# Who widens the kept counts, one or two accumulators, and the order of work between stages, in a graph network kernel

### What does this kernel compute?

```python
h = jnp.maximum(_layernorm(x, axis=-1), 0.0)
x = x + _L0_gnn_ref(h, edge_index, edge_attr_4, edge_attr_32, ...)   # messages, summed by destination
h = jnp.maximum(_layernorm(x, axis=-1), 0.0)

def _mean_aggregate(x, src, dst, num_nodes):
    summed = jax.ops.segment_sum(x[src], dst, num_segments=num_nodes)
    deg = jax.ops.segment_sum(jnp.ones((src.shape[0],), x.dtype), dst, num_segments=num_nodes)
    return summed / jnp.maximum(deg, 1.0)[:, None]

def _sage_conv(x, src, dst, W_l, b, W_r):
    agg = _mean_aggregate(x, src, dst, x.shape[0])
    return agg @ W_l + b + x @ W_r

h1 = jax.nn.relu(_sage_conv(h, src, dst, W1_l, b1, W1_r))
return x + _sage_conv(h1, src, dst, W2_l, b2, W2_r)
```

### Which lines change?

ScalarE widens all five pieces of a unit; before, VectorE widened piece 2. VectorE adds even windows into `acc` and odd ones into a new `acc_odd`, and an add waits for the add two before it. A pass adds `acc_odd` to `acc` at the end of each of the two stages. In the prologue the scaling of `si` and the split of the bias stand earlier on VectorE, and TensorE's products with `si` stand ahead of its waits for the weights and the bias. Between the aggregations the new features are copied and split piece by piece, from other banks, with 64 columns for a block instead of 128, and the residual is added after that.

```diff
@@ gpsimd
                 if ph == 1:
                     gps.memset(batch_src[:, :], 0).then_inc(cleared, 1)
+                    gps.memset(acc_odd[:, :], 0.0)
                     pool.wait_ge(sums_turned[0], BLOCKS // TURNED)
                 else:
+                    pool.wait_ge(merged[0], -(-NODES // CHUNK))
+                    gps.memset(acc_odd[:, :], 0.0)
                     pool.wait_ge(sage1_summed, -(-NODES // CHUNK))
@@ scalar
-            ACT_PIECES = [p for p in range(PIECES) if p != 2]
+            ACT_PIECES = list(range(PIECES))
@@ tensor
-            pe.wait_ge(w2_ready, 1)
-            pe.wait_ge(bias_in, 2 * PARTS * 16)
             pe.wait_ge(h_t_ready[0], 1)
...
             last.then_inc(si_summed, 1)
+            pe.wait_ge(w2_ready, 1)
+            pe.wait_ge(bias_in, 2 * PARTS * 16)
...
-                            if p == 2:
-                                pe.wait_ge(dve_pieces[ph - 1], u + 1)
-                            else:
-                                pe.wait_ge(act_pieces[ph - 1], u * (PIECES - 1) + (p + 1 if p < 2 else p))
+                            pe.wait_ge(act_pieces[ph - 1], u * PIECES + (p + 1))
...
                         for b in range(BLOCKS):
-                            last = nc.tensor.matmul(psum[:TILE, b // 4, (b % 4) * 128:(b % 4 + 1) * 128],
-                                                    of_block(h1_t, b), sage2[:, :], start=True, stop=True)
-                            if b % 4 == 3 or b == BLOCKS - 1:
+                            at = b % PIECE * 2 * FEAT
+                            last = nc.tensor.matmul(psum[:TILE, Y_BANK + b // PIECE, at:at + 2 * FEAT],
+                                                    of_block(h1_t, b), sage2[:, 0:2 * FEAT], start=True, stop=True)
+                            if b % PIECE == PIECE - 1:
                                 last.then_inc(y_summed, 1)
-                        pe.wait_ge(y_left, 1)
                     else:
-                        pe.wait_ge(late_added[1], (UNITS - BEFORE) * ADDS)
+                        pe.wait_ge(merged[1], -(-NODES // CHUNK))
                         turn_sums(1)
@@ vector
+            dve.wait_ge(par_in, PAR_IN)
+            vec.tensor_scalar(si[:, :], si[:, :], float(SI_SCALE), None, ALU.mult).then_inc(si_scaled, 1)
+            dve.wait_ge(w2_ready, 1)
+            for k in range(PARTS):
+                vec.tensor_copy(bias_parts[:, k, :], bias_left[:, :]).then_inc(bias_split, 1)
...
             dve.wait_ge(graph_in, GRAPH_IN)
             vec.tensor_copy(src_f[:, :], src_all.bitcast(I32))
...
-                    if ph == 2:
-                        dve.wait_ge(y_ready, 1)
                     for p in range(PIECES):
                         a, z = p * PIECE, (p + 1) * PIECE
+                        if ph == 2:
+                            got = psum[:TILE, Y_BANK + p, 0:PIECE * 2 * FEAT].rearrange("p (b f) -> p b f", f=2 * FEAT)
+                            dve.wait_ge(y_summed, p + 1)
+                            vec.tensor_copy(h[:, a:z, :], got[:, :, 0:FEAT]).then_inc(y_ready, 1)
+                            dve.wait_ge(y_ready, p + 1)
                         done(vec.tensor_copy(top[:, a:z, :], h[:, a:z, :]))
...
-                            dve.wait_ge(sem_of[ph - 1], before + m)
-                        elif m:
-                            dve.wait_ge(sem_of[ph - 1], m)
-                        to = acc[0:rows, bass.ds(at, w)]
+                            dve.wait_ge(sem_of[ph - 1], before + max(m - 1, 0))
+                        elif m > 1:
+                            dve.wait_ge(sem_of[ph - 1], m - 1)
+                        to = (acc, acc_odd)[m % 2][0:rows, bass.ds(at, w)]
                         vec.tensor_tensor(to, to, windows[0:rows, g, off:off + w], ALU.add
                                           ).then_inc(sem_of[ph - 1], 1)
...
-                        if not (known and u in (BEFORE, UNITS - 1)):
-                            widen(u + 1, True)
                         words = [unit_place(u, g) for g in range(UNIT)]
...
-                        widen(BEFORE + 1, True)
                         over_batches(dve, n_pass, batch, move)
...
                     dve.wait_ge(late_added[ph - 1], (UNITS - BEFORE) * ADDS)
+                    for a in range(0, NODES, CHUNK):
+                        z = min(a + CHUNK, NODES)
+                        vec.tensor_tensor(acc[0:ROWS, a:z], acc[0:ROWS, a:z], acc_odd[:, a:z], ALU.add
+                                          ).then_inc(merged[ph - 1], 1)
```

More of the change, by code:

```diff
@@ L60 @@
 BEFORE = 12
+Y_BANK = 3
 BATCH = GROUPS - KEPT
@@ L210, in gnn @@
         inv_deg = sb("inv_deg", [ROWS, NODES])
+        acc_odd = sb("acc_odd", [ROWS, ACC])
         h1_t = sb("h1_t", [HID1, NODES])
@@ L297, in gnn @@
         act_pieces = [sem(f"act_pieces{ph}") for ph in (1, 2)]
-        dve_pieces = [sem(f"dve_pieces{ph}") for ph in (1, 2)]
         parts_ready = [sem(f"parts_ready{ph}") for ph in (1, 2)]
@@ L310, in gnn @@
         moved = [sem(f"moved{ph}") for ph in (1, 2)]
+        merged = [sem(f"merged{ph}") for ph in (1, 2)]
         ef_in = [sem(f"ef_in{s}") for s in range(2)]
@@ L705, in _, with unit @@
                     std_and_table(1)
-                def unit(u, c, again, ph=ph, widen=widen):
+                def unit(u, c, again, ph=ph):
                     if ph == 2 or again or c:
@@ L720, in _ @@
                     last.then_inc(h1_ready, 1)
-                    act.wait_ge(y_ready, 1)
+                    act.wait_ge(y_ready, PIECES)
                     act.dma_start(tables[2].rearrange("(p b) f -> p b f", b=BLOCKS), h[:, :, :]
@@ L753, in turn_sums @@
                         last.then_inc(sums_turned[k], 1)
-            turn_needs = {5: ADDS, 6: 2 * ADDS}
+            turn_needs = {3: 1, 5: ADDS, 6: 2 * ADDS}
             turn_h(0)
@@ L873, in sum_batch @@
                         pe.wait_ge(batch_hot_ready[ph - 1], nb)
+                        if ph == 2:
+                            pe.wait_ge(y_left, 1)
                         for g in range(BATCH):
@@ L978, in _ @@
             vec.tensor_copy(more_passes[:, :], span_f[:, :]).then_inc(span_ready, 1)
+            dve.wait_ge(par_in, PAR_IN)
[3 more added lines that the diff above has]
+                vec.tensor_copy(bias_parts[:, k, :], bias_left[:, :]).then_inc(bias_split, 1)
+                dve.wait_ge(bias_split, 2 * k + 1)
+                if k + 1 < PARTS:
+                    vec.tensor_tensor(bias_left[:, :], bias_left[:, :], bias_parts[:, k, :],
+                                      ALU.subtract).then_inc(bias_split, 1)
+                    dve.wait_ge(bias_split, 2 * k + 2)
             dve.wait_ge(graph_in, GRAPH_IN)
@@ L1003, in _ @@
             done(last)
-            dve.wait_ge(par_in, PAR_IN)
-            vec.tensor_scalar(si[:, :], si[:, :], float(SI_SCALE), None, ALU.mult).then_inc(si_scaled, 1)
             dve.wait_ge(filled, 1)
@@ L1014, in _ @@
             done(vec.tensor_copy(steps_row[:, :], steps_f[:, :]))
[L1015 to L1022, removed]
             dve.wait_ge(si_summed, 1)
@@ L1158, in _ @@
                     over_groups(dve, n_pass, lead, messages, end, place_windows)
+                    dve.wait_ge(counts_kept, n_pass * (KEPT * NQ))
                     for k in range(BLOCKS // TURNED):
@@ L1185, in _ @@
                                           ).then_inc(parts_ready[ph - 1], 1)
[L1187 to L1192, removed]
                     def placed(at):
@@ L1222, in add_window @@
                         if before is not None:
-                            dve.wait_ge(sem_of[ph - 1], before + m)
-                        elif m:
-                            dve.wait_ge(sem_of[ph - 1], m)
-                        to = acc[0:rows, bass.ds(at, w)]
+                            dve.wait_ge(sem_of[ph - 1], before + max(m - 1, 0))
+                        elif m > 1:
+                            dve.wait_ge(sem_of[ph - 1], m - 1)
+                        to = (acc, acc_odd)[m % 2][0:rows, bass.ds(at, w)]
                         vec.tensor_tensor(to, to, windows[0:rows, g, off:off + w], ALU.add
                                           ).then_inc(sem_of[ph - 1], 1)
-                    dve.wait_ge(counts_kept, n_pass * (KEPT * NQ))
-                    widen(0, False)
+                    if ph == 2:
+                        for p in range(PIECES):
+                            a, z = p * PIECE, (p + 1) * PIECE
+                            got = psum[:TILE, Y_BANK + p, 0:PIECE * 2 * FEAT].rearrange("p (b f) -> p b f", f=2 * FEAT)
+                            last = vec.tensor_tensor(x[:, a:z, :], x[:, a:z, :], got[:, :, FEAT:2 * FEAT], ALU.add)
+                        last.then_inc(y_left, 1)
                     vec.tensor_copy(rel[:, :, :], rel0[:, :, :])
@@ L1251, in _, with unit @@
                     batch_adds = dve.snap(n_pass * (BATCHES * HALVES * ADDS))
```

(8 more changed lines are left out.)

### What does the profiler show before the change?

The page is one execution under the profiler, slowest core; times in us unless marked ns, Lnnn a source line. Parts: engine busy times, 40 slices in busy tenths (PEclk is TensorE's granted clock), DMA queues, the critical chain, the costliest instruction groups (busy, mean ns, idle before and its releaser), DMA issues.

```text
span 1053.0 us, 19183 instructions
## 1 busy us (share of the span) xinstructions
PE 651.4 (62%) x3836; PEld 412.8 (39%) x3837; DVE 755.4 (72%) x1962; ACT 588.1 (56%) x1440; POOL 541.3 (51%) x566
## 2 busy tenths in 40 slices
PE   2568778788777878777877845453542556453512
PEld 1434444444444444444444543232331434232402
DVE  6289999999999999999999976433323363334233
ACT  2068887878877887877885424544421265354200
POOL 2367777777777777777777714750000137600000
PEclk9588998988999898999898756666665666666665
DMA  3011111111111111111111102000000000000000
GB/s 105 13 28 26 27 25 24 24 25 24 25 25 21 25 24 24 25 24 25 25 26 27 22 2 69 14 12 0 0 1 1 1 21 14 13 0 0 2 0 16
DMA packets 27943, 21.12 MB, mean 20 GB/s; under 512 B 12490, under 2 KB 26965, under 8 KB 27800
## 3 DMA queue, kind: packets, MB, share of 16 engines
q0 software_dynamic: 16800, 8.64, 5.5%
q1 hardware_dynamic: 9724, 10.17, 3.9%
q10 hardware_dynamic: 1372, 1.82, 0.6%
HBM read 18.96 MB, written 1.61 MB: 20 GB/s over the span
## 4 chain that ended last, share of the span: by engine, by line
DVE 51%; issue 22%; DVEq 17%; PE 8%; DMA 1%; SPq 0%; ACT 0%; ACTq 0%
DVE column_hot L1123 9%; DVE prod L1089 9%; DVE acc L1227 8%; DVE prod L1087 6%; DVEq L1227 6%; DVEq L1201 4%; PE psum L865 3%; DVE piece L1191 2%; DVE msg L1099 2%; DVEq L1212 2%; DVE dprod L1061 2%; DVE prod L1085 2%; DVE acc L1054 1%; DVE factors L1070 1%; DVEq L1123 1%
## 5 line engine op out<-in xcount | busy, mean ns | idle before, releaser
L498 POOL DMA_INDIRECT gath<-table,src_slot x425 | 435.5, 1025 | 165.1 <-issue 125.3
L865 PE MATMUL psum<-piece,parts 125*128 125x260 bf16 x750 | 147.1, 381 | 187.0 <-DVE piece L1191 172.5
L1227 DVE TENSOR_TENSOR acc<-acc,psum 96x20 f32 (+3 forms) x510 | 85.8, 168 | 224.0 <-DVE acc L1227 127.5
L685 ACT CAST piece<-adjacency 128x1300 bf16 (+1 forms) x120 | 144.4, 1271 | 138.1 <-PE psum L865 137.9
L865 PEld LDWEIGHTS psum<-piece,parts 125*128 125x128 bf16 x750 | 97.6, 134 | 235.6 <-DVE piece L1191 172.0
L1099 DVE TENSOR_REDUCE msg<-prod 125x240 f32<-125x1920 f32 x85 | 181.7, 2138 | 1.0
L806 PE MATMUL psum<-column_hot,row_hot 125*128 125x500 bf16 (+1 forms) x375 | 123.9, 399 | 60.7 <-ACT adjacency L637 57.2
L637 ACT CAST adjacency<-psum 128x500 f32 (+3 forms) x225 | 114.2, 508 | 79.2 <-PE psum L806 79.2
L792 PE MATMUL psum<-w,hid 64*125 64x256 f32 x850 | 153.0, 398 | 0.0
L819 PE MATMUL psum<-hot,msg 125*96 125x48 f32 x850 | 95.3, 263 | 61.0 <-DVE acc L1054 36.4
L523 POOL DMA_INDIRECT batch_rows<-table,batch_src x100 | 94.4, 944 | 65.7 <-DVEq L1234 35.9
(11 more groups left out here) (147 smaller groups left out, 679.9 us busy)
## 6 DMA issues: line engine op xcount, KB each, us to landing
gath<-table,src_slot POOLq DMA_INDIRECT x425
ef<-in_ef_t_dram SPq DMA_DIRECT2D x85, 46.9 KB
ef<-in_ef_t_dram SPq DMA_DIRECT2D x85, 31.2 KB
batch_rows<-table,batch_src POOLq DMA_INDIRECT x100, 2.4
table<-h ACTq DMA_DIRECT2D x3, 390.6 KB
inv_deg<-inv_row SPq DMA_DIRECT2D x1, 1171.9 KB, 6.8
sh_all<-in_sh_dram SPq DMA_DIRECT2D x1, 830.1 KB
x<-in_x_dram SPq DMA_DIRECT2D x1, 390.6 KB
```

Of the source, the lines that this page charges most:

```text
L498: pool.indirect_dma_start(out=gath[r][:, t, :], out_offset=None, in_=tables[0], in_offset=bass.IndirectOffsetOnAxis(ap=src_slot[r][:, t:t ...
L685: nc.scalar.copy(piece[p][:, :, :], adjacency[:, bass.ds(u * UNIT, UNIT), p * PIECE * CW: (p + 1) * PIECE * CW]).then_inc(act_pieces[ph - ...
L865: last = nc.tensor.matmul(applied_ps[c], parts[:, p * PIECE + b, :], piece[p][0:TILE, :, b * CW:(b + 1) * CW], start=(p == 0 and b == 0), ...
L1227: vec.tensor_tensor(to, to, windows[0:rows, g, off:off + w], ALU.add).then_inc(sem_of[ph - 1], 1)
```

### How fast was the old version?

| what | value |
|---|---|
| time, median of 3 runs | 1057.4 us (1056.68 to 1057.84) |
| profiled execution, time | 1054.73 us |
| profiled execution, span | 1053.0 us |
| VectorE busy | 755.4 us (72%) |
| TensorE matmul busy | 651.4 us (62%) |
| ScalarE busy | 588.1 us (56%) |
| GpSimd busy | 541.3 us (51%) |
| chain that ended last, by engine | VectorE 51%, issue 22%, VectorE's queue 17%, TensorE 8% |
| adds into `acc` (line 1227), 510 | 85.8 us busy, 224.0 us idle ahead |
| VectorE busy, 640 to 758 us (stage 1, units) | 47.60 us of 118 |
| ScalarE busy, 640 to 758 us | 57.65 us |
| TensorE busy, 640 to 758 us | 57.36 us |
| GpSimd's wait for the first table store, seen between 19 and 57 us | 20.5 us |

### Faster or slower?

The kernel now needs 6.8% less time.

The changed kernel took 985.2 us (median of 4 runs, 984.9 to 986.4) against 1057.0 us before (median of 4 runs, of which the 1057.4 us above had three): ratio 0.9322, 95% interval 0.9306 to 0.9338, 71.9 us less. The profiled executions have spans of 984.7 and 1053.0 us, 68.3 us apart: the profiled one was the slowest of the changed kernel's four, 986.4 us.

What follows compares the result with a forecast made beforehand. The prediction took VectorE to set the pace in both aggregation stages. Its terms, 2 x 12.5 (casts) + 23 (accumulator) - 8 (merges) + 4 (new features) + 4 (prologue) = 48 us off, gave 1009 us, range 978 to 1034.

Steps and rivals of the forecast that it cites:

- the adds: In both aggregation stages, the second accumulator loosens a wait: 0.045 us for each of 510 adds, 23 us.
- the casts: Both stages, ScalarE takes VectorE's cast: 9.5 us a stage between units, 3 us at its start and ahead of the batch.
- the prologue: Freed products start about 10 us sooner, but a first gather near 41 us lets only about 4 us be kept.
- The upper bound named beside it, 60 us: Top of the range, 0 to 60 us, given for the second accumulator's gain over 510 adds.
- The merges give back 8 us: One merge pass over the accumulator in each stage, as long as the pass of 3.82 us: 8 us lost in all.
- Splitting the new features piece by piece between the stages: Between the aggregations, the second stage's first add comes forward by about 4 us beyond the casts.
- The way to a slower kernel that was named: Both stages: address reading fills the casts' time, adds stay queue-bound, only merges count: 1065 us; chance of slower 0.03.

### Why was the prediction right on the total, and wrong in its parts?

The kernel took 985.2 us; forecast were 1009 us, 978 to 1034. The direction and the range hold. The sum of 48 us came together from terms that were wrong in both directions, so it is in part luck that the total came within 24 us: the adds were put 32 us too low, the casts 18.5 us too high and the prologue 6 us too low.

**Main cause.** The kernel is 71.9 us faster mainly because an add of VectorE no longer waits for the add just before it. With both accumulators kept and only this wait put back, the changed kernel took 1042.9 us, 57.8 us more. The second accumulator with the looser wait, alone in the kernel before, gave 47.8 us net of its merge passes (7.6 us of work). How it works is seen in what VectorE's queue does for an add. The trace of the kernel before has one to three register steps (ALU_OP, FUSED_REGOPS) ahead of each of the 510 adds, three for 300 of them and two for 182, and it names the semaphore that the add has to wait for on the first of these steps, not on the add (steps of the queue and adds of the line; count: ns, shortest/median/longest, first and last start in us):

```profile
L1227 DVEq ALU_OP  x782: 40/45/50, 646.3 to 1038.5; - x196
L1227 DVEq FUSED_REGOPS  x510: 46/55/119, 646.3 to 1038.6; - x170
L1227 DVE TENSOR_TENSOR acc<-acc,psum x510: 154/171/174, 646.4 to 1038.7; 96x20 f32 x150, 32x20 f32 x20
```

The kernel before, chain that ended last (start us, us, what; "DVEq" is VectorE's queue), from the last adds of a unit over the cast and the words to the first add of the next:

```profile
671.50 0.18 DVE acc L1227
671.71 0.04 DVEq L1227
671.78 0.04 DVEq L1227
671.86 0.06 DVEq L1227
671.91 0.05 issue
671.96 0.18 DVE acc L1227
...
672.75 0.09 DVE piece L1191
672.84 0.04 issue
672.88 0.31 DVEq L1201
673.19 0.04 issue
673.23 0.19 DVEq L1201
...
676.37 0.04 DVEq L1260
676.41 0.05 issue
676.46 0.05 DVEq L1223
676.51 0.05 issue
676.56 0.04 DVEq L1227
676.63 0.05 DVEq L1227
676.69 0.05 issue
676.73 0.18 DVE acc L1227
```

An add of 0.18 us starts at 671.50. Only 0.21 us later does the queue start on the next one, and it needs 0.25 us for three register steps and the issue: 0.46 us. For a window whose column needs one step less it is 0.38. With the looser wait these steps run while the add before still works, and the spacing falls to the length of the queue's work alone: 0.29 and 0.21 us in unrolled units. In the changed kernel the first of the steps starts as early as 0.15 us before the add just ahead has ended; in the kernel before none starts until it has ended. In loop units and the batch the number to wait for is itself computed in a register; that step had been hidden and now counts, so the spacing there is 0.37 and 0.30, and 0.27 on average in the batch, where it was 0.36. Worked out for both stages, with 14 distances in each of 6 unrolled and 9 loop units and 28 in the batch: 2 x (6 x 14 x 0.17 + 9 x 14 x 0.09 + 28 x 0.09) = 56 us, beside 55.3 us less idle time ahead of the adds when the accumulator was changed alone.

The Trainium skill, page "Perfetto Trace Analysis", section "Per-engine timelines", has it that a VectorE instruction is handed to a wait queue, after which the sequencer is free for the next one, while a sequencer-only instruction holds the sequencer until its semaphores are satisfied. The trace agrees: the queue reads words from 672.88 us on while the cast of 672.75 us still runs; and with the wait on a register step, that step starts 0.03 us after the add before it has ended (671.71 against 671.68), and none behind it starts sooner.

**"The second accumulator is worth 0.045 us an add, 23 us": wrong, too small by more than half.** The prediction reasoned that only what stands ahead of the wait could overlap. It is the other way round: the wait now refers to an add that is already done, so everything behind it overlaps as well, and the add's own time leaves the path. It was 0.11 us an add (55.3 us over 510). The upper bound named beside it, 60 us, was close to the 55.3 us.

**"Handing the cast to ScalarE gives 9.5 us a stage and 3 us at its start and ahead of the batch, 25 us for both stages": wrong, about four times too large.** With ScalarE widening all five pieces alone the kernel took 1050.0 us, 6.5 us less. The mechanism had been named (the cast mostly covers VectorE's reading of five address words), but not followed to its end: the queue begins to read the words 0.13 us after the cast has started (672.88 against 672.75) and takes until 676.4, 3.5 us, so the cast of 1.51 us ends long before. The first add then follows at 676.73, right behind its own register steps. The profile names TensorE as what ended such gaps (59.9 us in 26 of them), but TensorE does not hold the add: in 15 of the 18 loop units the queue has no pause above 0.05 us from the cast to the first add. The gap of a loop unit went from 4.46 to about 4.2 us, not to 3.6. The prediction had measured it by the gap of 3.20 us without a cast, but that one stands between unrolled units, where a word's address is a constant and a word takes 0.62 us; in a loop unit it takes 0.71 us, and more steps follow. At the start of each stage the cast did stand on the path: 1.4 us were gained there, about as forecast. With the words read ahead of the cast the kernel took 1084.2 us, 27.0 us more: that is what the cast costs where it has nothing to run under. Ahead of the batch the same cast was hidden as well (gap 1.02 us with it, 2.53 without).

**"The merges give back 8 us": right.** They are 7.6 us of work, and in the changed kernel the stretches with a merge are 4.2 and 3.8 us longer.

**"Splitting the new features piece by piece between the stages gives 4 us beyond the casts": right.** Alone it took 4.2 us off (interval 2.4 to 5.5).

**"The prologue keeps only 4 us, as the first gather starts near 41 us": wrong.** The new order of the prologue alone took 9.8 us off. The 20.5 us that GpSimd waited for the table were counted on from about 20 us, where the stretch looked at begins (19 us) and the table's store is issued (20.5 us). They had begun long before, at 6.3 us: the kernel before has its first gather at 26.82 us and its fifth, the last of group 0, ends near 33.2, so group 0 was there before the products with `si` were done, at 51.2 us in the old order and at 40.9 us in the new one.

**The way to a slower kernel that was named** (the reading of the words grows into the time that the casts leave, the adds stay bound by the queue, 1065 us) was half true: the reading does stay, and the adds are bound by the queue still, but at 0.21 to 0.37 us from start to start instead of 0.38 and 0.46.

The parts measured alone (accumulator with its wait and merges, casts, prologue, transition) add up to 47.8 + 6.5 + 9.8 + 4.2 = 68.3 us, 3.6 us less than the whole. About 2 us of that may be the adds, whose looser wait is worth 57.8 us in the changed kernel and about 55.4 in the kernel before (47.8 net and 7.6 of merges); each term has an interval of some 1.6 us to either side, and the rest stays open.

### What carries over to other kernels?

Where a small instruction takes its address from a register, look at what the wait ahead of it is attached to: if register steps follow the wait, they are on the path once for every instruction, and a wait for one instruction further back (with a second buffer to make it safe) can take much of it off: here the idle time that ended with the add before fell from 127.5 to 36.4 us. An engine's busy time does not tell what moving an instruction away will give: first see whether its queue has work of its own to do under it; 45 us of casts left and 6.5 us were gained. A wait that is listed for a stretch of time may have begun before it: find the row of the instruction that ended it before its length is added to anything.

### What did the runs show of the hardware that was not expected?

- Reading one word from memory into a register of VectorE's queue takes 0.30 us, and 0.6 to 0.7 us with the register steps around it; five words take about 3.5 us in a loop unit, and this goes on beside a running cast.
- Two adds in a row into the same tile and into different tiles are spaced alike, 0.38 and 0.46 us, when the wait is the same.
- The products for the new features took 12.04 us with 128 columns and 11.93 us with 64 (50 matmuls with float32 weights of 64x125 elements taken with a stride, granted clock 0.61 in the stretches around both): half the columns saved 0.11 us.
